# A 12-block transformer in one program: exponents moved, gates ranked together, biases added early, norms merged

### What is the reference?

```python
def _layernorm(x, axis=-1, eps=1e-05):
    m = jnp.mean(x, axis=axis, keepdims=True)
    v = jnp.var(x, axis=axis, keepdims=True)
    return (x - m) / jnp.sqrt(v + eps)
...
# _L1_attn_ref (16 heads; layer 3's local attention ends in the same way, + bout)
    out = jnp.einsum('bhts,bshd->bthd', att, v).reshape(b, t, k)
    return jnp.einsum('btk,ok->bto', out, Wu) + bu
...
# _L1_ffn_ref
        router_logits = jax.nn.sigmoid(x @ gate_w + gate_b)
        expert_values, expert_indices = jax.lax.top_k(router_logits, k=TOP_K)      # 2 of 16
        expert_values = expert_values / jnp.sum(expert_values, axis=-1, keepdims=True)
...
# _L2_xattn_ref
        e = jnp.einsum('bnd,bmd->bnm', h_enc, h_dec)
        a = jax.nn.softmax(e, axis=1)
        c = jnp.einsum('bnm,bnd->bmd', a, h_enc)
...
# _L2_attn_ref, first step
            var = jnp.mean(jnp.square(x), axis=-1, keepdims=True)
            return x * jax.lax.rsqrt(var + eps) * w
...
    x = x + _L1_attn_ref(_layernorm(x, axis=-1), ...)
    x = x + _L1_ffn_ref(_layernorm(x, axis=-1), ...)
    x = x + _L2_xattn_ref(ctx_1024, _layernorm(x, axis=-1))
    x = x + _L2_attn_ref(_layernorm(x, axis=-1), ...)
```

### What was edited?

- Layer 2, cross attention: the second batch's maxima are finished (`peak`) right behind the scores, and its two exponents run on ScalarE between the copies of the first batch, behind groups 1 and 4.
- Between layer 2's cross attention and its self attention, the layer norm and the root-mean-square norm that follows it are one: with variance v and mean m of X, (X - m) / sqrt(v (1 + e) + 1e-5 e), e being float32's epsilon. Each tile is done by itself. In layer 0 the two layer norms in a row are merged in the same way.
- Layer 1, feed-forward: the gates of all four tiles are ranked by operations of four times the size, split into `rank_compare` (behind expert 0's low part) and `rank_weigh` (behind expert 1's low part, which moves ahead of expert 0's gated sums).
- The output biases of layer 1's and layer 3's self attention are added to X by GpSimd ahead of the attention, instead of by VectorE at its end.

```diff
@@ -369,14 +369,11 @@
...
 
-        def addout_dve(tag, dst, extra=None, stage=None, ln=None):
...
 
             for t in range(NT):
                 dv.wait_ge(pe, tag, t)
                 dv.e.tensor_tensor(dst[:, t, :], tile[tag, t][:, 0:256], dst[:, t, :], ALU.add).then_inc(*dv.at(tag, t))
-                if extra is not None:
-                    dv.wait_ge(dv)
-                    dv.e.tensor_tensor(dst[:, t, :], dst[:, t, :], extra(t), ALU.add).then_inc(*dv.at(tag, "x", t))
                 if t == NT - 1 and stage is not None:
                     end(dv, stage)
...
@@ -1167,22 +1164,19 @@
...
                 ln_a("ln0", X, t)
             u, r2, mr = wst[:, 8:12], wst[:, 12:16], wst[:, 16:20]
+            dv.wait_ge(dv)
+            dv.e.tensor_scalar(u, mv[:, :, 1], 1.0 + 1e-5, 1e-10, ALU.mult, ALU.add).then_inc(*dv.at("ln0b", "var"))
+            dv.wait_ge(ac, "ln0b", "sd")
+            dv.e.reciprocal(r2, r2).then_inc(*dv.at())
+            dv.wait_ge(dv)
+            for t in range(NT):
+                dv.e.tensor_scalar(XR[:, t, :], X[:, t, :], mv[:, t, 0:1], r2[:, t:t + 1], ALU.subtract,
+                                   ALU.mult).then_inc(*dv.at("ln0b", t))
             dv.wait_ge(ac, "ln0", "sd")
             dv.e.reciprocal(rs[:, :], rs[:, :]).then_inc(*dv.at())
             dv.wait_ge(dv)
-            dv.e.tensor_tensor(u, mv[:, :, 1], rs[:, :], ALU.mult).then_inc(*dv.at())
-            dv.wait_ge(dv)
-            dv.e.tensor_tensor(u, u, rs[:, :], ALU.mult).then_inc(*dv.at("ln0b", "var"))
             dv.e.scalar_tensor_tensor(out=mr, in0=mv[:, :, 0], scalar=-1.0, in1=rs[:, :], op0=ALU.mult,
                                       op1=ALU.mult).then_inc(*dv.at("ln0", "mr"))
-            dv.wait_ge(ac, "ln0b", "sd")
-            dv.e.reciprocal(r2, r2).then_inc(*dv.at())
-            dv.wait_ge(dv)
-            dv.e.tensor_tensor(r2, r2, rs[:, :], ALU.mult).then_inc(*dv.at())
-            dv.wait_ge(dv)
-            for t in range(NT):
-                dv.e.tensor_scalar(XR[:, t, :], X[:, t, :], mv[:, t, 0:1], r2[:, t:t + 1], ALU.subtract,
-                                   ALU.mult).then_inc(*dv.at("ln0b", t))
 
...
@@ -1194,11 +1188,9 @@
             xattn_act(0)
...
-            ac.wait_ge(dv, "ln0", "var", NT - 1)
+            ac.wait_ge(dv, "ln0b", "var")
+            ac.e.activation(wst[:, 12:16], wst[:, 8:12], ACT.Sqrt).then_inc(*ac.at("ln0b", "sd"))
             ac.e.activation(rs[:, :], mv[:, :, 1], ACT.Sqrt, bias=epsl[:, 0:1], scale=1.0).then_inc(*ac.at("ln0", "sd"))
-            ac.wait_ge(dv, "ln0b", "var")
-            ac.e.activation(wst[:, 12:16], wst[:, 8:12], ACT.Sqrt, bias=epsl[:, 0:1], scale=1.0).then_inc(
-                *ac.at("ln0b", "sd"))
             ac.e.preload_act_table(ACT.Exp)
 
...
@@ -1641,8 +1633,8 @@
                     dv.e.tensor_scalar(Q2[i][:, m, :], tile["a1", "q", m], par[:, i:i + 1], None, ALU.mult).then_inc(*dv.at())
                 dv.mark("a1", "q", m)
             attn_dve(A1)
-            dv.wait_ge(d_l1a)
-            addout_dve("o1a", X, lambda t: bu, "l1a", "ln1f")
+            dv.wait_ge(po, "xb1")
+            addout_dve("o1a", X, "l1a", "ln1f")
...
@@ -1654,6 +1646,11 @@
             after(po, "l1x")
             po.wait_ge(po)
             po.e.memset(VT2, 0.0).then_inc(*po.at("a1", "vz"))
+            po.wait_ge(d_l1a)
+            for t in range(NT):
+                po.wait_ge(dv, ("a1", "ln"), t)
+                po.wait_ge(po)
+                po.e.tensor_tensor(X[:, t, :], X[:, t, :], bu, ALU.add).then_inc(*po.at("xb1"))
             attn_pool(A1)
...
@@ -1690,10 +1687,12 @@
...
-        ll = WB[:, 1600:1856].rearrange("p (a b) -> p a b", a=16)
+        ll = WB[:, 1600:1856].rearrange("p (t a b) -> p t a b", t=1, a=16).to_broadcast([128, 4, 16, 16])
         G, Gr = view(WK, 0, 64, 4, 16), view(WK, 64, 64, 4, 16)
-        gs = WK[:, 128:136]
-        cmpA, cmpB = view(WK, 256, 256, 16, 16), view(WK, 512, 256, 16, 16)
+        gs = WK[:, 128:132]
+        cmpA, cmpB = view(WK, 12288, 1024, 4, 16, 16), view(WK, 13312, 1024, 4, 16, 16)
+        gj = G.rearrange("p t (a b) -> p t a b", a=1).to_broadcast([128, 4, 16, 16])
+        gi = G.rearrange("p t (a b) -> p t a b", b=1).to_broadcast([128, 4, 16, 16])
         AT = [view(WK, 1024 + 512 * i, 512) for i in range(3)]
         SG = [view(WK, 3072 + 512 * i, 512) for i in range(3)]
...
@@ -1742,29 +1741,30 @@
...
         def l1f_dve():
-            def rank(t):
-                g = G[:, t, :]
-                gj = g.rearrange("p (a b) -> p a b", a=1).to_broadcast([128, 16, 16])
-                gi = g.rearrange("p (a b) -> p a b", b=1).to_broadcast([128, 16, 16])
-                dv.wait_ge(ac, "gate", t)
-                dv.wait_ge(dv)
+            def rank_compare():
+
+                for t in range(NT):
+                    dv.wait_ge(ac, "gate", t)
                 dv.e.tensor_tensor(cmpA, gj, gi, ALU.is_equal).then_inc(*dv.at())
                 dv.e.tensor_tensor(cmpB, gj, gi, ALU.is_gt).then_inc(*dv.at())
                 dv.wait_ge(dv)
                 dv.e.tensor_tensor(cmpA, cmpA, ll, ALU.mult).then_inc(*dv.at())
+
+            def rank_weigh():
+
                 dv.wait_ge(dv)
                 dv.e.tensor_tensor(cmpA, cmpA, cmpB, ALU.add).then_inc(*dv.at())
                 dv.wait_ge(dv)
-                dv.e.tensor_reduce(Gr[:, t, :], cmpA, AX, ALU.add).then_inc(*dv.at())
+                dv.e.tensor_reduce(Gr, cmpA, AX, ALU.add).then_inc(*dv.at())
                 dv.wait_ge(dv)
-                dv.e.scalar_tensor_tensor(out=Gr[:, t, :], in0=Gr[:, t, :], scalar=2.0, in1=g, op0=ALU.is_lt,
-                                          op1=ALU.mult).then_inc(*dv.at())
+                dv.e.scalar_tensor_tensor(out=Gr, in0=Gr, scalar=2.0, in1=G, op0=ALU.is_lt, op1=ALU.mult).then_inc(*dv.at())
                 dv.wait_ge(dv)
-                dv.e.tensor_reduce(gs[:, t:t + 1], Gr[:, t, :], AX, ALU.add).then_inc(*dv.at())
+                dv.e.tensor_reduce(gs, Gr, AX, ALU.add).then_inc(*dv.at())
                 dv.wait_ge(dv)
-                dv.e.reciprocal(gs[:, t:t + 1], gs[:, t:t + 1]).then_inc(*dv.at())
+                dv.e.reciprocal(gs, gs).then_inc(*dv.at())
                 dv.wait_ge(dv)
-                dv.e.tensor_scalar(g, Gr[:, t, :], gs[:, t:t + 1], None, ALU.mult).then_inc(*dv.at("rank", t))
+                dv.e.tensor_tensor(G, Gr, gs.rearrange("p (t a) -> p t a", a=1).to_broadcast([128, 4, 16]), ALU.mult).then_inc(
+                    *dv.at("rank"))
 
...
@@ -1791,15 +1791,16 @@
                     dv.e.tensor_tensor(AT[i % 3], SG[i % 3], tile["eu", i], ALU.mult).then_inc(*dv.at("eu", i))
                 if i == 0:
                     low_act(0)
-                if i < 2:
-                    rank(2 * i)
-                    rank(2 * i + 1)
+                    rank_compare()
+                if i == 1:
+                    low_act(1)
+                    rank_weigh()
                 if i:
                     j = i - 1
                     dv.wait_ge(po, "xa")
-                    dv.wait_ge(dv, "rank", NT - 1)
+                    dv.wait_ge(dv, "rank")
                     for t in range(NT):
-                        if t == 2 and i < 17:
+                        if t == 2 and 1 < i < 17:
                             low_act(i)
                         dv.wait_ge(pe, "ed", j, t // 2 * 2, 1)
                         if j:
@@ -1921,6 +1922,14 @@
...
 
+            def rms_b(t):
+
+                dv.wait_ge(ac, "rms2", "sd", t)
+                dv.e.reciprocal(rs[:, t:t + 1], rs[:, t:t + 1]).then_inc(*dv.at())
+                dv.wait_ge(dv)
+                dv.e.tensor_scalar(XR[:, t, :], X[:, t, :], mv[:, t, 0:1], rs[:, t:t + 1], ALU.subtract, ALU.mult).then_inc(
+                    *dv.at("rms2", t))
+
...
@@ -1931,8 +1940,7 @@
                         dv.wait_ge(pe, "s2", n, q)
                         dv.e.tensor_reduce(mxs[:, t * 16 + c:t * 16 + c + 1], tile["s2", n, q], AX, ALU.max).then_inc(
                             *dv.at("s2", n, q))
-                if bb == 0:
-                    peak(0)
+                peak(bb)
             for bb in range(2):
                 for g in range(8):
                     n = (bb * 8 + g) * 2
@@ -1952,19 +1960,21 @@
                     if t == NT - 1:
                         end(dv, "l2x")
                     ln_a("ln2a", X, t)
-                if bb == 0:
-                    peak(1)
-            for t in range(NT):
-                ln_b("ln2a", X, XN, t)
+                    dv.wait_ge(dv)
+                    dv.e.tensor_scalar(rs[:, t:t + 1], mv[:, t, 1:2], 1.0 + EPS2, 1e-5 * EPS2, ALU.mult, ALU.add).then_inc(
+                        *dv.at("rms2", "var", t))
+                    if t == 2:
+                        rms_b(0)
+            for t in range(1, NT):
+                rms_b(t)
 
         def l2x_act():
-            def expx(bb):
-                for q in range(2):
```

(77 more changed lines are left out.)

### Where does the old version spend its time?

One profiled execution on the slowest core, in us unless ns is written; L12 is line 12 of the kernel. 1 busy time (PEld: TensorE's weight loads), 2 busy tenths in 40 slices (PEclk: granted clock), 3 DMA queues, 4 the chain that ended last, 5 costly groups with the idle time before them and its releaser, 6 DMA issues.

```text
span 2082.9 us, 36948 instructions
## 1 busy us (share of the span) xinstructions
PE 1902.7 (91%) x13683; PEld 1193.7 (57%) x13683; DVE 1357.7 (65%) x3230; ACT 1219.6 (59%) x2770; POOL 542.5 (26%) x697
## 2 busy tenths in 40 slices
PE   7999999998998899999999877898898799788998
PEld 4555555554565455555555556657556688564656
DVE  3776668883767577667796567531356898477383
ACT  3787778895435288778888452342155687164251
POOL 2111111122621111011100355200033466164151
PEclk9999999999999699999999788999999899999999
DMA  9777567760113677667761213333101242200110
GB/s 207 155 147 146 116 129 149 146 136 1 41 41 55 122 143 144 124 115 154 148 94 17 84 34 107 112 103 99 46 21 59 85 123 72 86 1 9 41 54 11
DMA packets 114225, 191.48 MB, mean 92 GB/s; under 512 B 17096, under 2 KB 67072, under 8 KB 107520
## 3 DMA queue, kind: packets, MB, share of 16 engines
q1 hardware_dynamic: 113056, 188.11, 41.2%
q10 hardware_dynamic: 992, 1.02, 0.2%
HBM read 135.20 MB, written 2.69 MB: 66 GB/s over the span
## 4 chain that ended last, share of the span: by engine, by line
PE 67%; DVE 21%; ACT 7%; issue 2%; DMA 1%; POOL 1%; SPq 0%; DVEq 0%; ACTq 0%; POOLq 0%
DVE WK L861 9%; PE PS L798 8%; PE PS L688 8%; PE PS L356 6%; PE PS L705 6%; PE PS L364 5%; PE PS L676 4%; PE PS L717 4%; PE PS L1886 3%; PE PS L1911 3%; PE PS L2319 3%; PE PS L465 2%; PE PS L2261 2%; PE PS L492 2%; PE PS L513 2%
## 5 line engine op out<-in xcount | busy, mean ns | idle before, releaser
L861 DVE TENSOR_REDUCE WK<-PS 128x1 f32<-128x1024 f32 x512 | 621.6, 1223 | 227.5 <-PE PS L688 163.1
L969 ACT ACTIVATE WK<-PS 128x512 f32<-128x512 f32 x840 | 464.5, 601 | 38.9 <-PE PS L688 24.4
L688 PEld LDWEIGHTS PS<-QSR,KSR 51*128 51x128 f32 x2048 | 251.5, 187 | 244.1 <-ACT WK L969 91.0
L688 PE MATMUL PS<-QSR,KSR 51*128 51x256 f32 x2048 | 379.5, 307 | 9.6 <-ACT WK L969 1.3
L676 PE MATMUL PS<-KSR,QSR 51*128 51x512 f32 x1024 | 371.4, 454 | 9.3 <-DVE WK L861 3.4
L798 PE MATMUL PS<-WK 128*32 128x256 f32 x2528 | 219.5, 394 | 0.6 <-ACT WK L953 0.5
L676 PEld LDWEIGHTS PS<-KSR,QSR 51*128 51x128 f32 x1024 | 186.4, 188 | 21.5 <-issue 13.4
L992 POOL TENSOR_TENSOR WK<-WK 128x512 fp32r<-128x512 f32 x62 | 79.3, 1279 | 442.5 <-ACT WK L930 230.7
L564 ACT ACTIVATE WK<-PS,WK 128x256 f32<-128x256 f32 (+1 forms) x320 | 140.6, 451 | 77.4 <-DVE WK L532 48.3
L590 POOL TENSOR_TENSOR WK<-WK 128x128 f32<-128x128 f32 (+1 forms) x128 | 64.9, 507 | 255.1 <-DVE WK L550 219.4
L594 POOL TENSOR_TENSOR WK<-WK 128x512 f32<-128x512 f32 x96 | 99.9, 1041 | 74.3 <-DVE WK L547 56.3
(11 more groups left out here) (360 smaller groups left out, 3548.0 us busy)
## 6 DMA issues: line engine op xcount, KB each, us to landing
KSR<-WK SPq DMA_DIRECT2D x381, 128.0 KB
WB<-in_ctxT SPq DMA_DIRECT2D x78, 512.0 KB, 5.0
WK<-in_ctxT SPq DMA_DIRECT2D x40, 512.0 KB, 4.1
WA<-in_ctxT SPq DMA_DIRECT2D x26, 512.0 KB, 5.2
WK<-in_ctx SPq DMA_DIRECT2D x8, 1024.0 KB, 6.0
WK<-in_ctx SPq DMA_DIRECT2D x16, 512.0 KB, 4.3
QSR<-scratch_q SPq DMA_DIRECT2D x48, 128.0 KB, 4.4
WB<-in_L3f_qkv SPq DMA_DIRECT2D x2, 1536.0 KB, 6.6
```

Of the source, the lines that this page charges most:

```text
L688: return pe.e.matmul(tile["S", L, s, i][:, j * 256:j * 256 + 256], KS[s % 4][HALF[i % 2], kt * 128:(kt + 1) * 128], QS[HALF[i % 2], g % 2, ...
L861: dv.e.tensor_reduce(mt[:, n:n + 1], tile["R", L, s, n].rearrange("p a b -> p (a b)"), AX, ALU.max).then_inc(*dv.at("R", L, s, n))
L969: ac.e.activation(PR[n % NPR], tile["S", L, s, i], ACT.Exp).then_inc(*ac.at("E", L, s, i))
```

### How fast was the old version?

| what | value |
|---|---|
| time, median of 3 (lowest to highest) | 2077.07 us (2073.99 to 2083.38) |
| the profiled execution: its time, its span | 2084.2 us, 2082.9 us |
| TensorE (PE) busy | 1902.7 us, 91% of the span |
| VectorE (DVE) busy | 1357.7 us, 65% |
| ScalarE (ACT) busy | 1219.6 us, 59% |
| GpSimd (POOL) busy | 542.5 us, 26% |
| chain that ended last, by engine | PE 67%, DVE 21%, ACT 7%, issue 2% |
| mean granted TensorE clock | 0.955 of full speed |

### What was expected?

TensorE, 91% busy, was taken to bound the kernel, so its waits counted. The terms 10.5 + 4 + 8.5 + 5 + 1.5 + 1 gave 30.5 us off 2077.1: 2046.6, taken as 2047, range 2037 to 2060 us.

### Faster or slower?

Run time went down by 1.3%.

| | kernel before | changed kernel |
|---|---|---|
| time, median (lowest to highest), runs side by side | 2080.23 us (2073.99 to 2096.30) | 2056.57 us (2045.79 to 2064.84) |
| ratio, 95% interval | | 0.9867 (0.9825 to 0.9909) |
| span of the profiled execution | 2082.9 us | 2044.5 us |
| PE, DVE, ACT, POOL busy | 1902.7, 1357.7, 1219.6, 542.5 us | 1884.8, 1346.8, 1218.4, 548.7 us |
| mean granted TensorE clock | 0.955 | 0.972 |

The changed kernel is faster by 1.3%, about 28 us by the ratio of the runs (the two medians lie 23.7 us apart). The two profiled executions differ by more, 38.4 us, so their difference has to be taken apart. Both kernels issue the same 13,683 matmuls, and the k-th of one can be set against the k-th of the other. In the next fence is the chain of waits of the changed kernel through layer 2's cross attention: start us, us, what.

The account below looks back on a forecast made before the run.

Parts of the forecast that it names:

- exponents of the second batch between copies: Layer 2's cross attention: of TensorE's 9.3 us pause about 1 stays, and the slow start behind mostly goes; 10.5 us saved.
- norms in front of layer 2's self attention merged: After layer 2's batch 1: one root leaves about 3 us of TensorE's wait, three of four tiles transposed meanwhile; 4 us.
- gates ranked at once: Layer 1's gates: 11.6 us wait shrinks to three 1.2 us comparisons, the low half and a second short wait; 8.5 us.
- layer 1's bias on GpSimd: Layer 1: DVE's extra adds, at a median of 1.28 us, all lie on the chain; 5 us saved.
- layer 3's bias on GpSimd: Layer 3: DVE's extra adds, at that row's fastest rate of 0.42 us each; 1.5 us saved.
- layer 0's norms by one root: Layer 0: the single root saves about 1 us.
- its upper side: Range up to 2060 us, for Pool's weight splits contending with the long comparisons and stretches at a lower granted clock.
- ScalarE's moved exponents: Part of the strongest slower case, about 2089 us in all: they hold back every second transposed tile; slower given 0.01.

### Why was the prediction right, and which of its terms were not?

The forecast was 2047 us, 30 us saved, within 2037 to 2060 us. The changed kernel took 2056.6 us, 1.3% less than the kernel before (ratio 0.9867, interval 0.9825 to 0.9909; when it was run again 0.9872, 0.9841 to 0.9902). The main cause is TensorE's pause between the two halves of layer 2's cross attention: with the exponents put back behind the first half that stretch was 11.1 us longer, nearly half of the whole gain. Term by term (each measured matmul by matmul in its own stretch, in one profile of each kernel):

| part | forecast us | measured with it undone, us |
|---|---|---|
| exponents of the second batch between copies | 10.5 | 11.1 |
| norms in front of layer 2's self attention merged | 4 | 3.9 |
| gates ranked at once | 8.5 | 6.4 |
| layer 1's bias on GpSimd | 5 | 0.8 |
| layer 3's bias on GpSimd | 1.5 | 1.5 |
| layer 0's norms by one root | 1 | 1.0 |
| sum | 30.5 | 24.7 |

The sum of 24.7 us lies in both intervals (19 to 36 us, and 20 to 33 us on the 2086.7 us of that comparison). The middle of the forecast was 9.6 us too low: 5.8 us are these terms (the gates and layer 1's bias together 6.3 us too high, the exponents 0.6 us too low), and 3.1 us are the kernel before, which took 2080.2 us side by side and 2077.1 when the forecast was made. The range held because its upper side had been left wide, for GpSimd and VectorE in each other's way and for the clock.

- **Exponents.** Read rightly from the chain: 9.3 us of pause, of which 0.5 stay (1 was allowed), and the slow transposes behind it (2.79 us for 12, then 1.53) went too. ScalarE's moved exponents delayed no copy: the changed kernel's chain has no wait for ScalarE in that stretch.
- **Norms.** Right in size and reason. Fewer steps of VectorE lie behind the last product, and 3 of the 8 transposes are done by then.
- **Gates.** The direction was right, the size 2.1 us too high. TensorE had waited 11.6 us in one piece; the forecast left 3.1 us of it, in two waits, the second called short. 5.8 us were left, and the second wait alone was 4.0 us: ahead of expert 2's low part VectorE still has the second half of the ranking and expert 0's gated sums to do, and the forecast gave that no price of its own. Of the 5.8 us some 2.4 are VectorE's operations standing behind GpSimd's weight subtractions: the low part of expert 1 took 1.85 us where 0.69 is its plain time, and the last product of the ranking, on 64 elements, 1.44 us where the same product took 0.23 us with no subtraction in its way. The timelines of VectorE and of GpSimd in the changed kernel:

```profile
...
1235.93 1.85 DVE L1773 TENSOR_TENSOR EAR<-WK,EAR 128x512 fp32r<-128x512 f32 x1 [0.70 <-ACT EAR L1838]
...
1241.09 1.44 DVE L1766 TENSOR_TENSOR WK<-WK 128x64 f32<-128x64 f32 x1
...
```

```profile
...
1235.42 1.81 POOL L1680 TENSOR_TENSOR EWR<-WA,EWR 128x768 fp32r<-128x768 f32 x1
...
1240.61 1.84 POOL L1680 TENSOR_TENSOR EWR<-WB,EWR 128x768 fp32r<-128x768 f32 x1
...
```

These holds are not what the change added, though. VectorE's timeline in the kernel before has them too, 1.9 us of them (0.77 and 1.50 us where later tiles took 0.17 and 0.23), so they explain 0.5 us of the shortfall:

```profile
...
1250.52 0.77 DVE L1760 SCALAR_TENSOR_TENSOR WK<-WK 128x16 f32<-128x16 f32 x1
...
1251.72 1.50 DVE L1767 TENSOR_SCALAR WK<-WK 128x16 f32<-128x16 f32 x1
...
```

- **Which half of the gates' change.** The forecast gave weight to the low part of expert 1 going ahead of the second half of the ranking. With the wide operations in the old order the block was only 0.4 us longer; with tile-wise operations in the new order it was 6.7 us longer. The saving is VectorE's shorter total: five operations of 1.22 us and four small ones replace four passes of nine operations, about 7 us for 12 where GpSimd is not in the way.
- **Layer 3's bias.** Right, with a slip on the way: four adds of 0.42 us are 1.7 us, and the forecast took 1.5.
- **Layer 1's bias.** The step that failed: "at a median of 1.28 us, all lie on the chain: 5 us". That is, each of VectorE's four adds was priced at its median duration. The 1.28 us was not the add's price. An add takes 0.43 us; the rest was time in which GpSimd held it back, and that time stayed when the adds left. With the adds on VectorE the adds wait 3.1 us in all, without them two normalizations wait 3.0 us. What is left is 2.05 us at the end of the attention, less 0.36 us that GpSimd's own adds cost at its start, less 0.9 us given back in the first products of the next block: 0.8 us. With GpSimd's splits moved out of the way the two normalizations were at 0.41 us each and the attention's end 3.3 us shorter, which shows the cause; with the adds on VectorE as well, three of the four took 0.42 us.

This agrees with the Trainium skill, page "SBUF — State Buffer", section "Who interferes with whom": VectorE's operations with two inputs in SBUF contend with a GpSimd instruction that reads SBUF, and its tensor_scalar in a mode of two ports shares a port pair with GpSimd, where whichever comes second waits for the whole of the other's instruction. Here 0.41 us became 2.05 behind a subtraction of 1.80. With the wait taken out, the term would have been 4 x 0.43, 1.7 us, from the shortest of the adds; 0.8 us were measured.

- **The two profiles.** They differ by 38.4 us, and 13 us of that are TensorE's clock in unchanged code: 10.0 at the start of layer 1's cross attention and 3.0 in its self attention. The kernel before had been profiled in an execution that lost both, the changed one in an execution that lost neither. Other kernels with the same code there lost 0, 2, 6.4 or 10 us in the first stretch and 0, 1.6, 3.0 or 7.4 in the second. The 25.4 us that are left fit the 24.7 us of the terms. The clock also fits the spread of the changed kernel's runs, 2045.8 to 2064.8 us: their mean granted clocks fall from 0.972 to 0.959 as the time rises.

The Trainium skill's page "TensorE: Matmul & The Clock Gate", Part 1, says that the number of slow matmuls varies from run to run of one kernel. It speaks of the matmuls at a kernel's start. The traces agree on the variation, and have it in the middle of a kernel as well: up to 17 us in two stretches.

### What carries over to other kernels?

A VectorE row whose longest time is four times its shortest has been waiting inside the instruction: take the shortest as its price, look at what GpSimd does at that moment, and expect the rest to move to the next operation instead of going away. Where a backlog of many small dependent operations holds up another engine, make them wider before you reorder them, and then start them in the time in which their engine stands idle. Compare two single profiles matmul by matmul, and set aside the stretches whose code is the same, before you call their difference the change's.

### What did the runs show of the hardware?

- TensorE can be busy without a break and stay at half clock for a long time: in the kernel with layer 2's exponents put back behind the first half, 20 us (1170 to 1190) at 0.50 with 10.00 of every 10 us busy, and 0.69 in the next 10 us. In the 10 us before that it had been busy for 6.66. In the changed kernel's own execution the clock was back some 14 us earlier in the program (7.4 us less lost at half speed). What decides this stays open. Of the three kernels in which GpSimd adds no bias ahead of this attention, and which are 0.36 us ahead at that point, two lost 3.0 us there and one 7.4, the others 0 or 7.4 and one 1.6; whether the 0.36 us has to do with it was not tried.
- GpSimd waits in the other direction too: its scaling of 768 elements took 1.81 us when it met VectorE's product of 1,024 elements, and 0.84 us where it met none.
- VectorE's float32 tensor_tensor took 0.43 us for 256 elements a partition, 0.68 for 512 and 1.22 for 1,024; on 4 to 64 elements it and its kin took 0.15 to 0.27 us.
